# A graph layer whose 128-record gather tiles run across bucket borders, with the tile at a border gathered once and copied

**Trace summary.** The page is one execution under the profiler, slowest core; times in us unless marked ns, Lnnn a source line. Parts: engine busy times, 40 slices in busy tenths (PEclk is TensorE's granted clock), DMA queues, the critical chain, the costliest instruction groups (busy, mean ns, idle before and its releaser), DMA issues.

```text
span 2433.0 us, 30683 instructions
## 1 busy us (share of the span) xinstructions
PE 1311.6 (54%) x9112; PEld 983.8 (40%) x9113; DVE 1336.9 (55%) x2311; ACT 455.0 (19%) x869; POOL 1675.6 (69%) x1828
## 2 busy tenths in 40 slices
PE   3999995535253535454535353535353535454543
PEld 2666664324242424343424242424242424343423
DVE  7999996654545454545454545454545454545440
ACT  4666663110101010101010101010101010101010
POOL 3444443777777777777777777777777777777775
PEclk8999997667676666676667666666666766676666
DMA  5444442222222222222222222222222222222222
GB/s 144 156 151 156 160 152 83 55 54 56 54 56 55 55 54 56 53 56 55 55 55 56 54 56 54 56 54 56 55 55 55 56 53 56 54 56 55 55 54 40
DMA packets 99019, 170.31 MB, mean 70 GB/s; under 512 B 32106, under 2 KB 47458, under 8 KB 98821
## 3 DMA queue, kind: packets, MB, share of 16 engines
q0 software_dynamic: 52576, 106.12, 17.1%
q1 hardware_dynamic: 46070, 63.80, 7.6%
q10 hardware_dynamic: 352, 0.14, 0.0%
HBM read 112.99 MB, written 57.82 MB: 70 GB/s over the span
## 4 chain that ended last, share of the span: by engine, by line
POOL 60%; issue 21%; PE 15%; DVE 2%; DMA 1%; POOLq 1%; SPq 0%; ACT 0%; DVEq 0%; ACTq 0%
POOL arena L458 60%; PE bank L1119 7%; PE bank L1104 3%; PE bank L1072 1%; POOLq L450 1%; PE bank L1111 1%; PE bank L1085 0%; DMA bucket_streams<-REC,IDXW 0%; PE bank L1112 0%; DMA stage<-in_edge_type 0%; PE bank L1234 0%; DVE stats L558 0%; PE bank L1094 0%; PE bank L1130 0%; DMA arena<-Z_messages,IDX 0%
## 5 line engine op out<-in xcount | busy, mean ns | idle before, releaser
L458 POOL DMA_INDIRECT arena<-Z_messages,IDX x1593 | 1507.3, 946 | 495.3 <-issue 485.3
L1234 PE MATMUL bank<-arena 128*128 128x128 f32 x3528 | 506.9, 316 | 773.4 <-DMA arena<-Z_messages,IDX 773.4
L1234 PEld LDWEIGHTS bank<-arena 128*128 128x128 f32 x3528 | 498.9, 232 | 783.0 <-issue 783.0
L766 DVE SCALAR_TENSOR_TENSOR O<-bank,X 128x128 f32<-128x128 f32 x49 | 14.3, 291 | 744.8 <-PE bank L1234 744.8
L1022 ACT COPY pay_all<-bank 128x1024 bf16<-128x1024 bf16 x147 | 108.0, 807 | 1373.4 <-PE bank L1201 1345.3
L758 DVE TENSOR_TENSOR arena<-stage,bank 128x512 f32<-128x512 bf16 x441 | 267.7, 679 | 0.3 <-PE bank L1222 0.2
L701 DVE TENSOR_TENSOR stage<-bank,NLF 128x4608 bf16<-128x4608 f32 x49 | 242.4, 4947 | 0.0
L1191 PE MATMUL bank<-stage,OHR 128*128 128x512 bf16 (+1 forms) x441 | 190.0, 594 | 24.2 <-DVE arena L758 20.1
L1222 PE MATMUL bank<-pay_all 128*128 128x256 bf16 x882 | 135.0, 282 | 114.5 <-DVE arena L758 109.7
L421 POOL DMA_INDIRECT bucket_streams<-REC,IDXW x50 | 53.8, 1075 | 199.9 <-ACT REC L955 188.5
L1119 PE MATMUL bank<-WT,HT 128*128 128x512 f32 x392 | 186.1, 614 | 0.0
(11 more groups left out here) (178 smaller groups left out, 1492.8 us busy)
## 6 DMA issues: line engine op xcount, KB each, us to landing
Z_messages<-stage SPq DMA_DIRECT2D x192, 256.0 KB
arena<-Z_messages,IDX POOLq DMA_INDIRECT x1593
X<-in_x SPq DMA_DIRECT2D x4, 768.0 KB, 12.5
out<-O SPq DMA_DIRECT2D x48, 64.0 KB
arena<-in_L_gnn_bases_w SPq DMA_DIRECT2D x1, 1024.0 KB, 14.5
bucket_streams<-arena SPq DMA_DIRECT2D x1, 882.0 KB
bucket_streams<-bucket_streams SPq DMA_DIRECT2D x49, 18.0 KB
RL<-bucket_streams SPq DMA_DIRECT2D x49, 18.0 KB
```

The costliest lines, as they stand in the source:

```text
L458: g.indirect_dma_start(Gbuf[par][:, k, :], None, Z, bass.IndirectOffsetOnAxis(IDX[par][:, k:k + 1], 0))\
L1234: mm = t_.matmul(bank[2][:, 0:EMB], OW[:, k, :], Gbuf[par][:, k, :], start=(k == 0), stop=(k == G - 1))
```

**Old kernel.**

- time, median of 3 runs: 2435.34 us (2434.72 to 2435.61)
- the profiled execution's own time: 2434.76 us
- its span in the profile: 2433.0 us
- GpSimd (POOL) busy: 1675.6 us, 69%
- VectorE (DVE) busy: 1336.9 us, 55%
- TensorE (PE) busy: 1311.6 us, 54%
- ScalarE (ACT) busy: 455.0 us, 19%
- chain that ended last: POOL 60%, issue 21%, PE 15%, DVE 2%, DMA 1%

**Reference program.**

```python
N, E_DIM, N_EDGES, R = 6250, 128, 200000, 16      # nodes, embedding, edges, relations
h = relu(layernorm(x))                             # (6250, 128)
semb, oemb = h[src] @ tokeys.T, h[src] @ toqueries.T
values = exp(sum(semb * relations[rel] * oemb, axis=1) / 128)
fr = src + N * rel
values = values / segment_sum(values, fr)[fr]
output = segment_sum(values[:, None] * h[dst], fr).reshape(16, N, 128)
weights = einsum('rb,bij->rij', comps, bases_w)
out = x + relu(einsum('rij,rnj->ni', weights, output))
```

**Modification.** The records of all buckets now stand in one dense stream: each bucket's records begin where those of the bucket before end, so that a tile of 128 can hold records of two buckets. Bucket b takes the tiles from the one in which its first record stands (tile 0) to the one in which its last record stands; tile 0 is not gathered, ScalarE copies it out of the other buffer, where it was gathered as the last tile of bucket b - 1 (bucket 0 is filled up so that its tile 0 holds only sentinels). Positions outside the bucket are masked by two bounds for each bucket (`LOHI`) instead of by sentinels. A bucket's gathers are thus tiles 1 to max(31, tiles) - 1. The gathers of tiles 1 to 29 count on four semaphores, by groups of 8 tiles; TensorE adds each group as it lands, then tile 0 and tiles 30 to 35. GpSimd waits before each group for the group two before to have landed. Offsets and bounds take a longer chain of small VectorE instructions ahead of the second stage, and each bucket has two join transfers instead of one.

```diff
@@ -50,14 +50,17 @@
     G = 36
     BCAP = G * P
     STRIDE = 2 * BCAP
-    FLOOR = 32
+    FLOOR = 31
+    MOST = (G - 1) * P
     BIG = 2048.0
     NBP = NB + NB % 2
     NS = 2 * NBP
     HC = TC // 2
     GW = 8
     NG = HC // GW
-    NREC = NS * STRIDE + P * WIN
+    TOP = (NS - 1) * STRIDE
+    NREC = -(-(TOP + E + 2 * BCAP) // (8 * WIN)) * 8 * WIN
+    assert NREC % P == 0 and TOP % P == 0
     HOLE = int(2 * BIG) + 1
     SENT = HOLE << 11
...
+        land = [s[f"land{k}"] for k in range(4)]
+        GROUP = 8
+        PACED = FLOOR - 1
+        FIRSTK = 1
+        group_tiles = [range(max(FIRSTK, GROUP * q), min(GROUP * (q + 1), PACED)) for q in range(4)]
         ost = [s["ost0"], s["ost1"]]
...
@@ -277,7 +288,10 @@
             sp.dma_start(X[LK:LASTN, NB - 1, :], x[(NB - 1) * P + LK:N, :]).then_inc(x_in[4], 16)
             sp.dma_start(Z[(HOLE - 1) * R:(HOLE + 1) * R, :], zrow[:, :]).then_inc(s["zrow"], 16)
             sp.wait_ge(s["marks_sb"], 1)
-            sp.dma_start(stream[NBP * STRIDE // P:(NBP + NB) * STRIDE // P, :].rearrange("(b s) p -> b (s p)", s=STRIDE // P)[:, 0:G * P], marks).then_inc(s["marks_st"], 16)
+            sp.dma_start(stream[STRIDE // P:(1 + NB) * STRIDE // P, :].rearrange("(b s) p -> b (s p)", s=STRIDE // P)[:, 0:G * P], marks).then_inc(s["marks_st"], 16)
+            sp.dma_start(stream[(NS - NB) * STRIDE // P:(NS - 1) * STRIDE // P, :].rearrange("(b s) p -> b (s p)", s=STRIDE // P)[:, 0:G * P],
+                         marks[0:NB - 1, :]).then_inc(s["marks_st"], 16)
+            sp.dma_start(stream[TOP // P - 1:TOP // P, :], marks[0:1, 0:P]).then_inc(s["marks_st"], 16)
 
 
             def store_z(i, par, skip, n=P):
@@ -302,21 +316,38 @@
             bad = sp.value_load(ROWI[0:1, 3 * NB:3 * NB + 1], min_val=0, max_val=16 * NB)
             with sp.If(bad < 1):
 
-                def join_halves(b):
-
-                    end = sp.value_load(ROWI[0:1, bass.ds(b + 3 * NB + 1, 1)], min_val=0, max_val=NB * STRIDE + BCAP)
-                    sp.dma_start(flat[:, bass.ds(end, BCAP)], flat[:, bass.ds((b + NBP) * STRIDE, BCAP)]).then_inc(s["join"], 16)
-
-                def bucket(b, par):
+                def join(b, half):
+
+                    at = sp.value_load(ROWI[0:1, bass.ds(b + (3 + half) * NB + 1, 1)], min_val=0, max_val=TOP + E + P)
+                    sp.dma_start(flat[:, bass.ds(at, BCAP)], flat[:, bass.ds((NS - 1 - half * NBP - b) * STRIDE, BCAP)])\
+                        .then_inc(s["join"], 16)
+
+                def load_records(b, par):
+                    row = sp.value_load(ROWI[0:1, bass.ds(b + 5 * NB + 1, 1)], min_val=0, max_val=(TOP + E) // P)
+                    sp.dma_start(RL[par][:, :], stream[bass.ds(row, G), :]).then_inc(rl[par], 16)
+
+                def bucket(b, par, rl_total):
                     if dyn(b) or b < NB:
-                        sp.wait_ge(s["join"], b * 16 + 16)
+
+                        sp.wait_ge(s["join"], b * 32 + 16)
                         sp.sem_inc(s["sp_go"], 1)
-                        if dyn(b) or b + 1 < NB:
-                            join_halves(b + 1)
+                        if dyn(b) or 1 <= b < NB - 1:
+
+                            join(b + 1, 0)
+                            sp.wait_ge(s["join"], b * 32 + 32)
+                            sp.sem_inc(s["sp_go"], 1)
                         if dyn(b) or b >= 2:
                             sp.wait_ge(s["rl_t"], b - 1)
                             sp.sem_inc(s["sp_go"], 1)
-                        sp.dma_start(RL[par][:, :], stream[bass.ds(b * (STRIDE // P), G), :]).then_inc(rl[par], 16)
+                        load_records(b, par)
+                    if dyn(b) or b + 1 < NB:
+                        sp.wait_ge(rl[par], rl_total)
+                        sp.sem_inc(s["sp_go"], 1)
+                        if not dyn(b) and b == 0:
+                            join(1, 0)
+                            sp.wait_ge(s["join"], 32)
+                            sp.sem_inc(s["sp_go"], 1)
+                        join(b + 1, 1)
                     if dyn(b) or b >= 2:
 
                         store_out(b - 2, par)
@@ -325,13 +356,13 @@
                     sp.wait_ge(s["o"], b + 1)
                     sp.dma_start(out[bass.ds(b * P, n), :], O[par][0:n, :]).then_inc(ost[par], 16)
 
-                join_halves(0)
-                bucket(0, 0)
-                bucket(1, 1)
+                join(0, 1)
+                bucket(0, 0, 16)
+                bucket(1, 1, 16)
                 with sp.Fori(0, (NB - 1) // 2 - 1) as j:
-                    bucket(j * 2 + 2, 0)
-                    bucket(j * 2 + 3, 1)
-                bucket(NB - 1, 0)
+                    bucket(j * 2 + 2, 0, j * 16 + 32)
+                    bucket(j * 2 + 3, 1, j * 16 + 32)
+                bucket(NB - 1, 0, None)
                 store_out(NB - 2, 1)
                 store_out(NB - 1, 0, LASTN)
...
@@ -416,7 +448,7 @@
                 if dyn(i) or i >= 1:
                     pool.wait_ge(s["scat"], i * 16)
                 else:
-                    pool.wait_ge(s["marks_st"], 16)
+                    pool.wait_ge(s["marks_st"], 48)
                 pool.sem_inc(s["pool_go"], 1)
                 g.indirect_dma_start(by_window, bass.IndirectOffsetOnAxis(IDXW[par][:, 0:1], 1), REC[par][:], None)\
                     .then_inc(s["scat"], 16)
@@ -451,12 +483,23 @@
                     pool.wait_ge(s["idx"], b + 1)
                     if dyn(b) or b >= 2:
                         pool.wait_ge(s["acc"], b - 1)
+                        pool.wait_ge(s["shared"], b - 1)
 
                     pool.sem_inc(s["pool_go"], 1)
 
+                    def group_landed(b, q):
+                        pool.wait_ge(land[q], (b + 1) * 16 * len(group_tiles[q]))
+                        pool.sem_inc(s["pool_go"], 1)
+
                     def tile(k):
+                        if k < PACED and k == group_tiles[k // GROUP][0]:
+
+                            if k >= 2 * GROUP:
+                                group_landed(b, k // GROUP - 2)
+                            elif dyn(b) or b >= 1:
+                                group_landed(b - 1, k // GROUP + 2)
                         g.indirect_dma_start(Gbuf[par][:, k, :], None, Z, bass.IndirectOffsetOnAxis(IDX[par][:, k:k + 1], 0))\
-                            .then_inc(gat[par], 16)
+                            .then_inc(land[k // GROUP] if k < PACED else gat[par], 16)
 
                     def tail(k):
                         with pool.If(n > k):
@@ -464,7 +507,7 @@
                             if k + 1 < G:
                                 tail(k + 1)
 
-                    for k in range(FLOOR):
+                    for k in range(FIRSTK, FLOOR):
                         tile(k)
                     tail(FLOOR)
 
@@ -651,17 +694,44 @@
...
@@ -651,17 +694,44 @@
             dve.wait_ge(s["ends_mm"], 1)
             chain(v.tensor_copy(NT[:, 0:1], bank[0][0:NB, 0:1]), "nt")
             chain(v.tensor_scalar(NT[:, 4:5], bank[0][0:NB, 1:2], 1.0, None, ALU.min), "nt")
-            chain(v.tensor_scalar(NTI[:, 0:1], NT[:, 0:1], float(P - 1), None, ALU.add), "nt")
+            col = lambda k: NT[:, k:k + 1]
+            chain(v.tensor_scalar(NTI[:, 0:1], col(0), float(P - 1), None, ALU.add), "nt")
+            chain(v.tensor_scalar(NTI[:, 1:2], NTI[:, 0:1], 7, 7, ALU.logical_shift_right, ALU.logical_shift_left), "nt")
+            chain(v.tensor_tensor(col(5), NTI[:, 1:2], col(0), ALU.subtract), "nt")
+            chain(v.tensor_scalar(col(7), PARI[:, 0:1], 0.0, None, ALU.is_equal), "nt")
+            chain(v.tensor_tensor(col(5), col(5), col(7), ALU.mult), "nt")
+            chain(v.tensor_tensor(col(5), col(5), col(0), ALU.add), "nt")
+            chain(v.tensor_scalar(col(7), col(5), 1.0 / 16.0, None, ALU.mult), "nt")
+
+            dve.wait_ge(s["nt_total"], 1)
+            chain(v.tensor_copy(col(8), bank[0][0:NB, 2:3]), "nt")
+            chain(v.scalar_tensor_tensor(out=col(9), in0=col(7), scalar=-16.0, in1=col(8), op0=ALU.mult, op1=ALU.add), "nt")
+            chain(v.tensor_scalar(NTI[:, 0:1], col(9), float(P - 1), None, ALU.add), "nt")
             chain(v.tensor_scalar(NTI[:, 1:2], NTI[:, 0:1], 7, None, ALU.logical_shift_right), "nt")
-            chain(v.tensor_scalar(NT[:, 1:2], NTI[:, 1:2], float(FLOOR), None, ALU.max), "nt")
+            chain(v.tensor_scalar(col(15), NTI[:, 1:2], float(TOP // P - 1), None, ALU.add), "nt")
+            chain(v.tensor_scalar(col(10), NTI[:, 1:2], float(P), None, ALU.mult), "nt")
+            chain(v.tensor_tensor(col(11), col(9), col(10), ALU.subtract), "nt")
+            chain(v.tensor_tensor(col(12), col(11), col(0), ALU.add), "nt")
+            chain(v.tensor_scalar(NTI[:, 0:1], col(12), float(P - 1), None, ALU.add), "nt")
+            chain(v.tensor_scalar(NTI[:, 1:2], NTI[:, 0:1], 7, None, ALU.logical_shift_right), "nt")
+            chain(v.tensor_copy(col(16), NTI[:, 1:2]), "nt")
```

(110 more changed lines are left out.)

**After the run.** Change in run time: -1.6%.

| | before | after |
|---|---|---|
| time, median of 8 runs | 2435.03 us | 2395.53 us (2395.26 to 2397.04) |
| ratio, 95% interval | | 0.9839 (0.9829 to 0.9850) |
| profiled execution's own time / span | 2434.76 / 2433.0 us | 2391.73 / 2389.9 us |
| gathers | 1593 | 1568 |
| first gather starts | 421.98 us | 421.66 us |

The change made the kernel 39.5 us, 1.6%, faster.

What follows compares the result with a forecast made beforehand. The prediction took GpSimd's row of gathers to bound the second stage. From 2435.3 us it took 32.5 for fewer gathers and 7 at the end, and added 1 ahead of the stage: about 2397 us, range 2388 to 2412.

Steps and rivals of the forecast that it cites:

- 26 gathers fewer at 1.25 us each: Second stage, GpSimd's row of gathers: about 1567 gathers instead of 1593, 32.5 us less, all on the path.
- 7 us less at the end: Behind the last landing: about 13 tiles of products (3.8 us) instead of 36 (10.56 us), some under the last landing.
- 1 us more ahead of the second stage: Before the second stage: some 24 more small VectorE operations, 5 us, hidden behind the last scatter's wait or costing 1 us.
- The danger named: GpSimd's new waits, second stage: 196 gaps of 0.3 us more, 59 us, time 2456 us; slower given 0.06.
- ScalarE's copy is free: Each bucket of the second stage: ScalarE's copy and the second join have most of a 40 us bucket to hide in.

**Why the prediction was right.**

The prediction was 2397 us, by 26 gathers fewer at 1.25 us each, 7 us less at the end, and 1 us more ahead of the second stage. Measured were 2395.53 us against 2435.03. Each term was found in its place; that of the end came out near its size in part by luck.

1. **The main cause: 25 gather instructions fewer, 31.3 of the 39.5 us.** GpSimd's row of gathers is the path through the second stage, at an even step of 1.25 us across bucket borders: 1592 steps between 421.98 and 2413.66 us before. (The prediction counted the 1592 to 2412.40 us, where the last gather but one starts; the step is 1.251 us and not 1.250, which changes nothing.) After, 1568 gathers stand in place of 1593. With the dense stream and the copied tile alone, without any sums or waits by groups, the kernel took 2403.32 us, 32.3 less than before in the same session. With the dense stream and the sums by groups kept, but the tile at each border gathered twice (49 gathers more), the kernel took 2457.24 us: 61.7 us more than after for 61.3 us of steps, and 22 us slower than before. So the dense stream gains only because the shared tile is copied; without that it adds gathers. One gather of the forecast 26 was off, in the last bucket, which was put at some 3 gathers more than its records need. Counted from the reference's inputs (which give the 1593 and 1568 gathers of the traces), the 200000 records and the 113 positions that fill up bucket 0 are 1564 tiles; the last bucket's 3363 records need 26 gathers behind the copied tile, and 30 are issued, 4 more: 1568.

2. **The end, forecast at 7 us, is 7.75 us shorter.** From the last gather's start to the end of the span were 19.34 us and are 11.59. The sums of the last bucket run while its gathers land, so 13 tiles of products are left of 36, as forecast. But they were priced at 3.8 us by the tiles of before, and took 4.85, with a granted clock of 0.64 instead of 0.77; so the products give 5.7 us and not the 6.8 of the sum. What makes up for it the prediction had only as some of the products lying under the last landing, with no number of its own: TensorE now waits for the last gather but one, a step of 1.25 us earlier, and that landing took 4.52 us where the last of before took 5.23 (0.7 us; why is open). With the groups alone on the old kernel the time was 8.1 us less; with the sums put back behind the whole bucket in the new one, 8.2 us more. In the middle buckets the sums by groups gain nothing: TensorE is not the path there, and its idle time was free.

3. **The extra work ahead of the second stage is hidden**, where up to 1 us was allowed for. The chain of small VectorE operations ends at 408.1 us in the trace after, 5.3 us later than before (forecast 5); the last scatters keep SyncE until 413.5, and the first gather starts at 421.66 instead of 421.98.

4. **The danger named, that GpSimd's waits for landed groups break the even step, did not come.** The list of waits puts 14.6 us of idle time down to landings, but in 48 gaps of 0.3 us, as long as every other gap. With the sums behind the whole bucket the kernel took 2403.32 us without GpSimd's waits and 2403.70 us with all of them. A gather's landing has a median of 2.5 us, and each group has 10 us in which the next one is issued.

5. **ScalarE's copy is free.** It waits 1678.9 us in all for landings, 0.3 us of copy behind each; ScalarE is busy 44.6 of the 400 us between 1500 and 1900, and the run without the copy, with each tile at a border gathered twice, cost 61.7 us more for 61.3 us of gathers: nothing was gained by its absence.

The sum: 31.3 (25 gathers at the step of 1.25 us of before) + 7.75 + 0.3 (first gather) = 39.4 us, beside 39.5 measured. It takes the same step for both kernels. The two profiled spans are 43.1 us apart (2433.0 and 2389.9), the other 3.8 us being the shorter step in the one profiled execution of after, of which the last section speaks.

**What to carry to other kernels.**

Where one engine issues an even row of small indirect transfers, price the change by the number of instructions, not by rows or bytes (here between 64 and 128 rows of 256 or 512 bytes): filling tiles across borders pays only as far as it takes instructions away. Here waits for work that was long done, branches between the instructions and a copy on an idle engine cost nothing beside such a row. Summing pieces as they land shortens only the end of the last round when the summing engine isn't the path.

**What the runs showed of the hardware.**

- The step of an indirect gather hangs hardly at all on its size: 1.249 us for 128 rows of 512 bytes, 1.248 us for 128 rows of 256 bytes, 1.217 us for 64 rows of 512 bytes. Whether one instruction that gathers several tiles has a smaller price for each was not tried.
- The step differs a little from one execution to another. In the profiled execution of after it is 1.2487 us and in that of the kernel without groups 1.2494 us; in the other four kernels with full tiles it is 1.2511 to 1.2519 us. The first two are also those whose profiled execution lies 3.8 us below the median of its runs (2391.73 beside 2395.53, 2399.49 beside 2403.32). 1567 times the 0.0024 us between 1.2487 and 1.2511 are 3.8 us; for the kernel without groups the same working gives 2.7. That the other runs had the longer step is inferred, since no trace of them exists; the cause is open.
- GpSimd's record of a gather (0.94 us) ends well before its data are there (median 2.5 us to landing, 4.5 us at the end of the span). The Trainium skill, page "Perfetto Trace Analysis", section "DMA Instruction — SWDGE (GPSIMD)", says that the record ends when the descriptors are written, not when the data have moved; the trace agrees.
- With the sums by groups TensorE's products take longer in the records, 373 ns against 318 ns with the sums behind the whole bucket, and PE is busy 1497.0 us against 1292.0. The granted clock is the cause: in the traces of these two kernels a record takes 421 ns (median) in stretches granted 0.5 (1.2 GHz) and 275 ns in those granted 1.0 (2.4 GHz), and 2097 of the 3528 records stand in stretches granted 0.5 with the groups, 940 without. The rows show one group of after, which ran behind 3.3 us of waiting, and then the start and the rest of one bucket's 72 records in a row with the sums behind the whole bucket. It cost nothing in the middle buckets, since GpSimd is the path there; at the end it is the 1 us by which 13 tiles took longer than forecast.

```profile
1529.30:1533.00 3.70, 3.70 (x16) 3.41 (x16) 2.66 (x1) 0.00 (x0) 2.79 (x4) 0.50 0.20 53
```

```profile
1504.40:1508.00 3.60, 3.60 (x17) 3.60 (x18) 0.00 (x0) 3.53 (x5) 2.69 (x4) 0.50 0.19 55
1508.00:1515.40 7.40, 7.40 (x58) 7.39 (x58) 0.00 (x0) 0.88 (x1) 5.64 (x6) 0.83 0.19 53
```

These rows give the stretch, its length, busy time and instructions of PE, PEld (TensorE's weight loads), DVE, ACT and POOL, then the granted clock, the share of the DMA engines and GB/s.
